# Transposing DMAs in place of TensorE transposes, and row maxima taken off in PSUM by a matrix product

## The edit

SyncE now issues two transposing DMAs a step, each from one pair's `d` (128 x 512 fp16) to `dt`; the TensorE transposes and ScalarE's copy are gone. GpSimd waits for the DMAs before it writes over `d`, TensorE before it weighs. VectorE's maxima are written as bf16; a TensorE product of the negative identity with the broadcast maxima adds them into the scores' PSUM bank, and ScalarE takes the exponential there in place. That product stands in TensorE's order after the weighing. The first half of the convolution (`conv_first`) now stands between the scores of the two halves of the heads, where the transposes were. The loads of layer 2's attention weights go from SyncE's queue to ScalarE's.

```diff
...
@@ -196,7 +197,7 @@
         causal = sb("causal", [P, C], F32)
         own_cols = sb("own_cols", [C, CORES_PER_BATCH], F32)
 
-        mx = sb("mx", [P, 2, TILES * HEADS], F32)
+        mx = sb("mx", [P, 2, TILES * HEADS], BF16)
         rs = sb("rs", [P, 2, TILES * HEADS], F32)
         rr = sb("rr", [P, 2, TILES * HEADS], F32)
 
@@ -309,7 +309,8 @@
         centres_loaded = [sem(f"centres_loaded{b}") for b in range(B)]
         borders_set = sem("borders_set")
 
-        differences_ready, scores_ready, differences_turned, turned_moved = (sem(n) for n in ("differences_ready", "scores_ready", "differences_turned", "turned_moved"))
+        differences_ready, scores_ready = (sem(n) for n in ("differences_ready", "scores_ready"))
+        differences_turned = [sem(f"differences_turned_{par}") for par in range(2)]
         maxima_ready, maxima_taken_off, exponentials_ready = (sem(n) for n in ("maxima_ready", "maxima_taken_off", "exponentials_ready"))
         mask16_ready, first_heads_scored = sem("mask16_ready"), sem("first_heads_scored")
         sums_ready, reciprocals_ready, weights_ready, weights_turned_ready = (sem(n) for n in ("sums_ready", "reciprocals_ready", "weights_ready", "weights_turned_ready"))
@@ -373,6 +374,9 @@
 
             return -(-points(t) // (GROUP * STRIPS))
 
+
+        def turned_count(done):
+            return 16 * PAIRS * (done // 2 + 1)
 
         def block_scores(t, n):
             return scores_ps[:, t % 2, 0:ROWS * n].rearrange("p (a c) -> p a c", c=ROWS)
@@ -456,24 +460,17 @@
                     sp.wait_ge(later_summed, JOBS)
                     sp.dma_start(w_up_area[:, 1:, :], w_a[:, 0:CHUNK].rearrange("(k p) n -> p k n", p=P)).then_inc(up_weights_loaded, 16)
                     sp.dma_start(w_route[:], w_r.rearrange("(k p) n -> p k n", p=P)).then_inc(router_loaded, 16)
-                else:
-
-                    sp.wait_ge(method_permuted, METHODS * 2)
-                    for n, part in enumerate(QKV_ORDER):
-                        raw = w_qkv[:, KC * n + 1:KC * (n + 1) + 1, :]
-                        if part < 2:
-                            sp.dma_start(raw, w_q[:, CHUNK * part:CHUNK * (part + 1)]
-                                         .rearrange("(k p) n -> p k n", p=P)).then_inc(qkv_weights_loaded[n], 16)
-                        else:
-                            sp.dma_start(raw[:, :, 0:KV], w_k.rearrange("(k p) n -> p k n", p=P)).then_inc(qkv_weights_loaded[n], 16)
-                            sp.dma_start(raw[:, :, KV:2 * KV], w_v.rearrange("(k p) n -> p k n", p=P)).then_inc(qkv_weights_loaded[n], 16)
-
-            sp.wait_ge(method_permuted, METHODS * len(LB))
-            for half in range(2):
-                first = (KC + 1) * half + 1
-                sp.dma_start(marks_area[:, first:first + KC, :],
-                             w_o[:, CHUNK * half:CHUNK * (half + 1)].rearrange("(k p) n -> p k n", p=P)).then_inc(out_weights_loaded, 16)
-
+
+                for t in range(ALL_STEPS):
+                    done = ALL_STEPS * L + t
+                    sp.wait_ge(differences_ready, done + 1)
+                    if t == 0:
+                        sp.wait_ge(first_points_ready, j + 1)
+                    if done >= 3:
+                        sp.wait_ge(weighed, done - 2)
+                    for q in range(PAIRS):
+                        sp.dma_start_transpose(G["dt"][:, t % 3, :, P * q:P * (q + 1)],
+                                               G["d"][:, t % 2, q, :]).then_inc(differences_turned[t % 2], 16)
 
             sp.wait_ge(differences_ready, 2 * ALL_STEPS)
             sp.dma_start(T["x1"][0:C], x.rearrange("b c n -> (b c) n")).then_inc(tokens_loaded, 16)
@@ -525,6 +522,7 @@
                     if base + t >= 2:
 
                         pool.wait_ge(scores_ready, base + t - 1)
+                        pool.wait_ge(differences_turned[t % 2], turned_count(base + t - 2))
                     b, at = place(t, b)
                     n_b = at - N * b
                     if t % STEPS == 0:
@@ -588,6 +586,7 @@
             act.wait_ge(ident_loaded, 16)
             act.activation(ident16[:], ident[:], ACT.Copy).then_inc(ident16_ready, 1)
             act.wait_ge(constants_loaded, 16 * 3)
+            act.activation(minus_ident16[:], ident[:], ACT.Copy, scale=-1.0)
             act.activation(mask16[:], same_point[:], ACT.Copy).then_inc(mask16_ready, 1)
 
 
@@ -718,19 +717,10 @@
                 M = OUT_CH[L]
 
 
-                def turned_out(t):
-                    act.wait_ge(differences_turned, base + t + 1)
-                    if base + t >= 3:
-                        act.wait_ge(weighed, base + t - 2)
-                    n = PAIRS * P * tiles(t)
-                    act.activation(G["dt"][:, t % 3].rearrange("p a c -> p (a c)")[:, 0:n], turned_ps[:, 0, :].bitcast(F16)[:, 0:n],
-                                   ACT.Copy).then_inc(turned_moved, 1)
-
-
                 def exponentials(t):
                     act.wait_ge(maxima_taken_off, base + t + 1)
                     n = tiles(t) * HEADS
-                    act.activation(block_scores(t, n), G["shifted"][:, 0:n], ACT.Exp,
+                    act.activation(block_scores(t, n), block_scores(t, n), ACT.Exp,
                                    scale=1.0 / 8.0).then_inc(exponentials_ready, 1)
 
 
@@ -755,6 +745,21 @@
                 for i in range(METHODS):
                     method_out(L, i)
                 sorted_out(L, 0)
+
+                if L:
+                    act.wait_ge(method_permuted, METHODS * len(LB))
+                    for n, part in enumerate(QKV_ORDER):
+                        raw = w_qkv[:, KC * n + 1:KC * (n + 1) + 1, :]
+                        if part < 2:
+                            act.dma_start(raw, w_q[:, CHUNK * part:CHUNK * (part + 1)]
+                                          .rearrange("(k p) n -> p k n", p=P)).then_inc(qkv_weights_loaded[n], 16)
+                        else:
+                            act.dma_start(raw[:, :, 0:KV], w_k.rearrange("(k p) n -> p k n", p=P)).then_inc(qkv_weights_loaded[n], 16)
+                            act.dma_start(raw[:, :, KV:2 * KV], w_v.rearrange("(k p) n -> p k n", p=P)).then_inc(qkv_weights_loaded[n], 16)
+                    for half in range(2):
+                        first = (KC + 1) * half + 1
+                        act.dma_start(marks_area[:, first:first + KC, :],
+                                      w_o[:, CHUNK * half:CHUNK * (half + 1)].rearrange("(k p) n -> p k n", p=P)).then_inc(out_weights_loaded, 16)
 
 
                 act.activation(small[:, 14:15], eps[:], ACT.Exp)
@@ -790,8 +795,6 @@
 
 
                 def step(t, par, b):
-                    if t < ALL_STEPS:
-                        turned_out(t)
                     for c in pool_chunks(L, t):
                         high_half_for_pool(c)
                     for c in dve_chunks(L, t):
@@ -1000,7 +1003,7 @@
                 base = ALL_STEPS * L
 
 
-                def gram(t, par):
+                def gram(t, par, conv_first):
 
                     pe.wait_ge(differences_ready, base + t + 1)
                     if t % STEPS == 0:
@@ -1024,24 +1027,24 @@
                         return ins
 
                     head_scores(0).then_inc(first_heads_scored, 1)
-                    if base + t >= 1:
-                        pe.wait_ge(turned_moved, base + t)
-                    for tile in range(TILES):
-                        for q in range(PAIRS):
-                            o0 = PAIRS * P * tile + P * q
-                            ins = pe.transpose(turned_ps[:, 0, :].bitcast(F16)[:, o0:o0 + P],
-                                               G["d"][:, par, q, P * tile:P * (tile + 1)], ident16[:])
-                    ins.then_inc(differences_turned, 1)
+                    conv_first()
 
                     pe.wait_ge(first_heads_scored, base + t + 1)
                     head_scores(1).then_inc(scores_ready, 1)
 
 
+                def take_maxima_off(t, par):
+
+                    pe.wait_ge(maxima_ready, base + t + 1)
+                    n = tiles(t) * HEADS
+                    pe.matmul(scores_ps[:, par, 0:n * ROWS], minus_ident16[:], over(mx[:, par], [[1, n], [0, ROWS]]),
+                              start=False, stop=True, skip_group_check=True).then_inc(maxima_taken_off, 1)
+
+
                 def weigh(t, par):
 
                     pe.wait_ge(weights_high, base + t + 1)
-                    if t == ALL_STEPS - 1:
-                        pe.wait_ge(turned_moved, base + t + 1)
+                    pe.wait_ge(differences_turned[t % 2], turned_count(base + t))
                     if base + t >= 1:
                         pe.wait_ge(weighed_moved, PAIRS * (base + t))
                     for n, a in enumerate(("a_hi", "a_lo")):
@@ -1091,21 +1094,24 @@
 
 
                 def step(t, par, b):
+                    def conv_first():
+                        if t + 1 < len(WARM_UP_LAYER[L]):
```

(22 more changed lines are left out.)

## What the kernel has to compute

```python
# neighbours: 4 space-filling curves, a window of k = 10 points along each
gf  = concat([center, neigh - center])              # per point, per neighbour
x16 = gf.astype(float16).astype(float32)            # (B*N, k, 512): 8 heads of 64
scores = einsum('bihd,bjhd->bhij', qh, qh) / 8      # 10 x 10 for a point and a head
attn   = softmax(scores, axis=-1)
out    = einsum('bhij,bjhd->bihd', attn, qh)
fused  = out @ W_lin.T + b_lin
h      = einsum('oc,bnkc->bonk', W_conv, fused)     # then instance norm, leaky relu, max over k
# layer 1, layer 2, a third convolution; then causal attention on 64 tokens; then a top-16 expert FFN
```

## Baseline

| what | us |
|---|---|
| time, median of 3 (lowest to highest) | 457.57 (457.36 to 458.8) |
| the profiled execution: its time / span of its slowest core | 458.43 / 456.6 |
| busy: PE, DVE, ACT, POOL | 342.6, 337.1, 300.7, 215.6 |
| stretch 125 to 150 (layer 1), 25 us: PE, DVE, ACT, POOL busy | 20.31, 25.00, 24.55, 20.28 |
| stretch 305 to 330 (layer 2), 25 us: PE, DVE, ACT, POOL busy | 19.79, 20.45, 24.62, 20.73 |
| one copy of the turned differences (ACT, L726), in these stretches | 1.02 |
| one subtraction of the maxima (DVE, L1624) | 0.61 |
| eight transposes (PE, L1032) / one mask product of 128 x 480 (PE, L1010) | 0.62 / 0.37 |
| all DMA packets: number, MB | 15439, 23.13 |
| granted TensorE clock, layer 1 stretch / layer 2 stretch (share of full) | 1.00 / 0.93 |

### One profiled run, no edit

One profiled execution on the slowest core, in us unless ns is written; L12 is line 12 of the kernel. 1 busy time (PEld: TensorE's weight loads), 2 busy tenths in 40 slices (PEclk: granted clock), 3 DMA queues, 4 the chain that ended last, 5 costly groups with the idle time before them and its releaser, 6 DMA issues.

```text
span 456.6 us, 18291 instructions; the slowest of 8 cores (449.8 to 456.6 us)
## 1 busy us (share of the span) xinstructions
PE 342.6 (75%) x8067; PEld 200.3 (44%) x8067; DVE 337.1 (74%) x851; ACT 300.7 (66%) x556; POOL 215.6 (47%) x201
## 2 busy tenths in 40 slices
PE   0320389698877888879979758787878788978986
PEld 0220359444444444534954324443434433344554
DVE  5999995678999899887045538887787864847675
ACT  2146171359999999993233659999999996024641
POOL 2074130437888666530022647888888863101410
PEclk9999989999999999999997879988989898999989
DMA  6200304710000000001439950000000000005030
GB/s 120 94 1 2 97 1 68 191 48 4 4 4 5 3 4 4 4 4 17 79 87 321 329 191 4 4 4 1 4 4 3 4 26 2 0 1 181 4 93 6
DMA packets 15439, 23.13 MB, mean 51 GB/s; under 512 B 4128, under 2 KB 7680, under 8 KB 15360
## 3 DMA queue, kind: packets, MB, share of 16 engines
q1 hardware_dynamic: 13552, 20.60, 15.9%
q10 hardware_dynamic: 1808, 1.36, 1.5%
HBM read 19.78 MB, written 0.08 MB: 43 GB/s over the span
## 4 chain that ended last, share of the span: by engine, by line
ACT 28%; PE 26%; DVE 23%; issue 17%; SPq 3%; POOL 2%; DMA 1%; ACTq 0%; DVEq 0%; POOLq 0%
ACT work L776 9%; ACT work L726 5%; PE weighed_ps L983 3%; PE conv_ps L972 3%; SPq L452 3%; ACT scores_ps L733 3%; ACT work L788 3%; PE conv_ps L1080 2%; PE conv_ps L1073 2%; DVE w_qkv L1418 2%; PE scores_ps L1020 2%; ACT w_qkv L704 2%; DVE w_qkv L1416 2%; ACT work L740 2%; PE turned_ps L1032 2%
## 5 line engine op out<-in xcount | busy, mean ns | idle before, releaser
L540 POOL TENSOR_TENSOR work<-work 128x480 f16<-128x480 f32 (+1 forms) x88 | 88.1, 1023 | 61.2 <-DVE work L1557 33.9
L776 ACT ACTIVATE work<-weighed_ps 64x480 f32<-64x480 f32 (+1 forms) x176 | 97.3, 553 | 6.8 <-PE weighed_ps L1057 5.7
L556 POOL TENSOR_TENSOR work<-work 128x512 f16<-128x512 f32 (+1 forms) x44 | 50.5, 1148 | 67.8 <-ACT work L740 67.8
L1073 PE MATMUL conv_ps<-work,w_nb 128*128 128x480 f32 (+1 forms) x88 | 48.1, 630 | 33.5 <-ACT work L788 33.5
L726 ACT ACTIVATE work<-turned_ps 128x1024 f16<-128x1024 f16 (+1 forms) x44 | 44.2, 1004 | 19.5 <-PE turned_ps L1032 18.6
L1618 DVE TENSOR_REDUCE mx<-scores_ps 128x16 f32<-128x480 f32 (+1 forms) x44 | 28.2, 640 | 37.8 <-PE scores_ps L1020 37.6
L1080 PE MATMUL conv_ps<-work,w_nb 128*128 128x480 f32 (+1 forms) x88 | 49.8, 650 | 0.0
L518 POOL TENSOR_TENSOR w_qkv<-w_qkv 128x512 bf16<-128x512 f32 x28 | 33.6, 1204 | 21.1 <-ACT w_qkv L704 19.9
L1020 PE MATMUL scores_ps<-work 64*32 64x30 f16 x2816 | 35.0, 175 | 7.6 <-issue 7.5
L1057 PEld LDWEIGHTS weighed_ps<-work 30*128 30x128 f16 x2752 | 26.6, 96 | 29.9 <-issue 29.7
L1020 PEld LDWEIGHTS scores_ps<-work 64*32 64x32 f16 x2816 | 24.6, 91 | 33.1 <-issue 28.7
(11 more groups left out here) (279 smaller groups left out, 683.4 us busy)
## 6 DMA issues: line engine op xcount, KB each, us to landing
w_qkv<-w_q SPq DMA_DIRECT2D x2, 2048.0 KB, 20.2
marks_area<-w_o SPq DMA_DIRECT2D x2, 2048.0 KB, 23.8
work<-key_scratch SPq DMA_DIRECT2D x4, 512.0 KB, 4.5
work<-feats SPq DMA_DIRECT2D x32, 64.0 KB, 2.5
w_up_area<-w_a SPq DMA_DIRECT2D x1, 2048.0 KB, 12.1
w_qkv<-w_a SPq DMA_DIRECT2D x1, 2048.0 KB, 10.6
w_qkv<-w_k SPq DMA_DIRECT2D x1, 1024.0 KB, 9.0
w_qkv<-w_v SPq DMA_DIRECT2D x1, 1024.0 KB, 11.8
```

The source lines that it names most:

```text
L540: ins = pool.tensor_tensor(over(G["d"][:, slot, g, 32 * first:], [[32, n // GROUP], [K, GROUP], [1, K]]), over(G["sorted_t"][:, b, g, cols ...
L556: pool.tensor_tensor(G["a_lo"][:, 1 - par, blocks], G["et"][:, 1 - par, blocks], G["a_hi"][:, 1 - par, blocks], ALU.subtract).then_inc(wei ...
L776: ins = act.activation(over(G["u"][rows, par, q, :], [[ROWS, STRIPS], [ROWS * STRIPS, tiles(t)], [1, ROWS]]), over(weighed_ps[rows, 0, c0: ...
L1073: pe.matmul(to, w_nb[:, L, 0, :], G["u"][:, par, 0, 0:n * K], start=True, stop=False)
```

## On the chip

The edit cost 9.8% of the run time.

The changed kernel takes 502.43 us (median of 4 runs, 501.1 to 504.37) against 458.13 (457.36 to 458.8): 1.0978 times as long, 95% interval 1.0947 to 1.1009, or 44.3 us more. The profiled execution's slowest core spans 500.3 us.

What follows compares the result with a forecast made beforehand. Bound: a wait cycle through in-order queues, 3.02 + 1.18 + 0.48 + 0.66 + 0.6 = 5.94 us a step. Added: 11 us layer 1, perhaps 2 layer 2, 7 guessed for clock and loads; 478 us, range 461 to 545.

Steps and rivals of the forecast that it cites:

- the ring: Steady steps: each exponential waits, through in-order queues, on ScalarE's previous step; 5.94 us a step, 11 us more in layer 1.
- the other terms: Within a step: exponential to convolution 3.02 us, 1.18 until the next TensorE work, second heads' scores 0.48 until maxima.
- The base that it was set against: Layer 1 before the change: 5.37 us a step, 0.57 less than predicted, over 19 steady steps.
- 7 us for the clock and the loads: Guessed addition for TensorE idling longer and transposing DMAs meeting 10 MB of weight loads in layer 2: 7 us.
- 2 for layer 2: Layer 2 steps, 5.89 us before the change: gains nothing and loses perhaps 2 us.
- The price of the transposing DMAs: Two DMAs a step have nearly two steps of slack until the weighing; no cost if a pair takes under 6 us.
- The way to a faster kernel: ScalarE's load is the limit and handovers overlap better: steps 5.0 and 5.4 us, about 442 us; chance of faster 0.13.
- that sum: The estimate of about 442 us, with steps of 5.0 us in layer 1 and 5.4 in layer 2.

## Review

### Why the prediction was wrong in size

**The main cause.** The changed kernel is slower because of the order of TensorE's work. The first half of a step's convolution, which waits for ScalarE's copy of the convolution before, was put between the scores of the two halves of the heads. With that, the maxima, the product and the exponential of a block wait for a copy that stands behind the previous block's exponential in ScalarE's queue. With only TensorE's order changed (all scores, product, then convolution) the kernel took 462.9 us against 502.4, so the order is worth 39.6 us, with what the clock makes of it. With only the convolution moved behind all scores, and the product left behind the weighing, it took 473.9: the convolution's place is worth 28.5 us and the product's another 11.0. With the product taken back and the convolution left between the scores it took 523.6, so the ring closes without the product too.

What is left besides the order nearly cancels. With the subtraction and the old order put back, and the transposing DMAs and moved loads kept, the kernel took 452.6 us, against 458.7 for the kernel before: they take 6.1 us off. The product with the exponential in place, in the best order tried, puts 10.3 on (462.9 against 452.6), nearly all in layer 1. Late steps there are 4.82 us long with the product and 4.48 with the subtraction; why the earlier ones differ by more stays open.

**The ring: right.** The prediction said that the exponential would come to hang on the previous step through the in-order queues, and added up 5.94 us a step. At the full clock the trace has 5.78. From the start of the maxima to the exponential it is 1.12 us where the prediction had 1.26; the other terms fit within 0.02. The direction, slower, followed from it.

**The base that it was set against: somewhat too long.** The prediction took 5.37 us for every step of layer 1 before the change. That is right up to 148 us; behind it ScalarE has no weights to split and steps are 4.85, over the layer 105.0 / 21 = 5.00. So the ring costs more than the 0.57 us a step that the prediction had. With four products of no use put into the gap of every step, which held the clock at 1.00, layer 1 took 118.4 us against 105.0: the ring's price there is 13.4 us, where the prediction had 11.

**The step that failed: 7 us for the clock and the loads.** The prediction had seen that TensorE would idle longer and that the transposing DMAs would meet 10 MB of weight loads at the start of layer 2. It put 7 us for both together, as a guess. They took 27.3: 15.5 for the clock, and 11.8 at the start of layer 2.

**The clock.** The granted clock of layer 1 fell from 1.00 to 0.81 on the slowest core, and steps in which TensorE did its part of the ring at the lower level (1.2 GHz) took 6.85 us instead of 5.78. With the four products of no use put into the gap of every step the clock was 1.00 again, and the kernel took 487.0 us instead of 502.4: the fall is worth 15.5 us. The Trainium skill, page "TensorE: Matmul & The Clock Gate", section "HAM oscillation — how this bites in real kernels", describes a kernel whose waits for DMA between groups of matmuls let TensorE fall back to the slow clock, again and again. The runs here agree that waits between matmuls do this: the waits are for another engine, 1.7 us a step, and the clock rose to 1.00 when they were filled.

**The start of layer 2.** The prediction did not see that ScalarE, which now issues the loads, stands still: from the end of its last copy of points to its next work it computes nothing for 20.7 us, and the six issues fill that time. On SyncE in the kernel before, the last four of them, in pairs, took 7.74 and 13.36 us, and held up nobody. Transposing DMAs landed after up to 14.0 us instead of 2.8, and held GpSimd for 14.85. The stretch up to the seventh step took 12.9 us longer than before. With the subtraction and the old order put back it still took 11.1 longer (58.9 against 47.8), so this loss comes with the DMAs and the moved loads and not with the ring. With the loads issued by GpSimd, ScalarE was free, yet GpSimd waited 21.90 us for a transposing DMA and the kernel took 506.5 us, so freeing ScalarE in this way wins nothing. How the loss divides between ScalarE's standstill and the late DMAs stays open; the loads were not put back to SyncE in any run.

The Trainium skill, page "DMA: Bandwidth & Descriptors", section "Issuing engines are not separate DMA queues", says that DMAs of all issuing engines interleave on the same 16 DMA engines. This case's traces agree: SyncE's transposing DMAs landed late beside loads of ScalarE's queue (14.0 us) and of GpSimd's (25.8). The section also says that the time on the sequencer to initiate a DMA is usually small relative to the DMA itself. For ScalarE it was not small here: it spent 7.37 us to issue one load of 2 MB that landed about 25 us after issue. GpSimd spent 0.88 us on the same load.

**The sum.** With the clock held at 1.00 the kernel took 487.0 us, 28.3 more than the kernel before, and its profile splits that increase: 13.4 us in layer 1 (the ring at the full clock), 11.8 at the start of layer 2 (59.6 against 47.8), -1.4 in the last 15 steps of layer 2 (86.5 against 87.9). With the 15.5 of the clock that is 39.3 of the 44.3 us. The other 5 lie mostly ahead of the first exponential of layer 1, which came 4.5 us later in that profile and 3.2 in the changed kernel's own. Most of that is TensorE's order again: the products that fill TensorE at the start of the layer, 3.17 us, now stand between the first block's two halves of scores. From that block's first product to its exponential it is 3.01 us before, 5.75 in the changed kernel, and 2.84 with all scores and the product in front. The prediction had no term for it. The rest is no more than what the cores of one execution differ by there (90.9 to 93.2 us before). The predicted 478 was an increase of 20 us: 11 for layer 1, 2 for layer 2 and 7 for clock and loads, against 13.4, -1.4 and 27.3.

**The price of the transposing DMAs: right.** "They cost nothing if a pair takes under 6 us": issue of one takes 1.27 us and it lands 2.8 us after issue, and with the DMAs and moved loads alone layer 1 took 97.8 us against 105.0, the last 15 steps of layer 2 78.2 against 87.9. The gain that the change could have brought was there, and was lost by what came with it.

**The way to a faster kernel** that the prediction gave, 442 us with steps set by ScalarE's load, did not come about. The nearest to it is the kernel with the DMAs and moved loads alone, at 452.6, with VectorE rather than ScalarE the busier in layer 1 (84.48 of 90 us). Its steps, 4.66 us in layer 1 and 5.22 in layer 2, are shorter than the 5.0 and 5.4 of that sum; it loses 11.1 us at the start of layer 2.

### What to carry to other kernels

In a software pipeline over in-order queues, follow each moved instruction round: what it waits for, what stands behind it, and whether what stands behind it feeds, through another engine's queue, the thing it waits for. An instruction that waits for an older block belongs behind the work that a newer block's chain needs, or busy time taken off two engines comes back as waits on all. Price such a ring against the mean step of the whole loop, and at both levels of TensorE's clock; and look which engine issues large loads: here ScalarE computed nothing for the 20.7 us in which it issued 10 MB. Look also at what else stands in a piece of work that is moved as a whole, here the products that fill TensorE at the start.

### What the runs showed of the hardware that was not expected

- Added useless work made the kernel faster: four matmuls a step in a 1.7 us gap took 502.4 us to 487.0 and the granted clock of layer 1 from 0.81 to 1.00. With a longer ring, 6.17 us a step, the clock was 0.72, and a step whose convolution ran at the lower level took 7.29 us. Cores that ran the same program in one execution had a granted clock of 0.81 to 0.92 in layer 1.
- ScalarE computed nothing for 20.7 us while it issued six loads, 10 MB, up to 7.37 us for one DMA of 2 MB. GpSimd issued the same six in 5.5 us, 0.88 for each DMA of 2 MB, and the slowest landed 34.6 us after issue.
- A transposing DMA of 128 x 512 fp16 between places in SBUF took 1.27 us to issue and 2.8 us to land. Beside the loads it took up to 14.0 us, and 25.8 us where GpSimd issued the loads. With the 88 of them the kernel has 63308 - 15439 more DMA packets, 544 for each, and the DMA engines' busy share in layer 1 is 0.23 instead of 0.02. In the kernel with the DMAs and moved loads alone the steps were shorter than before all the same, 4.66 us against 5.00 in layer 1.
